# One written-out front program for a decoder block: position tables, projections and cross-attention setup together, with the first attention loads inside it

**Profiler page.** How to read it: one execution, slowest core, us unless ns; L and a number is a source line. 1 busy time by engine, 2 the same in 40 slices (tenths; PEclk the granted TensorE clock), 3 DMA queues, 4 the chain that set the end, 5 groups by cost and what they waited for, 6 DMA issues and landing times. The chain is left out here.

```text
span 1558.4 us, 19555 instructions
## 1 busy us (share of the span) xinstructions
PE 1333.0 (86%) x6324; PEld 604.3 (39%) x6324; DVE 869.3 (56%) x1245; ACT 834.8 (54%) x1004; POOL 665.7 (43%) x463
## 2 busy tenths in 40 slices
PE   2987369999999999996799993697999999999920
PEld 0433112222222222222355543564666666666610
DVE  1332348888888888884354543674434433433436
ACT  0766059999999999994465551001222222222237
POOL 0322047777777777773443521201333333333222
PEclk7999669999999999998898995589999999999965
DMA  4788592247226432233221101941111111111155
GB/s 116 249 291 292 163 364 75 69 101 248 75 69 236 112 76 69 72 81 92 89 68 54 41 1 41 369 167 52 48 45 45 48 45 48 45 45 48 38 173 163
DMA packets 118177, 176.10 MB, mean 113 GB/s; under 512 B 10433, under 2 KB 78694, under 8 KB 117542
## 3 DMA queue, kind: packets, MB, share of 16 engines
q1 hardware_dynamic: 109286, 154.99, 32.3%
q0 software_dynamic: 6816, 18.62, 3.8%
q10 hardware_dynamic: 1984, 1.30, 0.3%
HBM read 114.58 MB, written 60.29 MB: 112 GB/s over the span
## 5 line engine op out<-in xcount | busy, mean ns | idle before, releaser
L489 DVE TENSOR_TENSOR sa_probs<-sa_sum,sa_strips 128x1024 f32<-128x1024 f32 x352 | 413.4, 1219 | 93.1 <-PE sa_sum L441 73.0
L531 POOL TENSOR_TENSOR sa_probs<-sa_probs,sa_factors 128x1024 f32<-128x1024 f32 x160 | 381.1, 2382 | 152.5 <-ACT sa_probs L507 125.2
L513 ACT ACTIVATE sa_probs<-sa_probs 128x1024 f32<-128x1024 f32 (+1 forms) x256 | 341.3, 1373 | 7.9 <-DVE sa_probs L489 7.9
L453 PE MATMUL sa_o<-sa_probs,sa_v 128*32 128x512 f32 x2048 | 274.0, 607 | 2.8 <-POOL sa_probs L531 2.3
L1888 PE MATMUL xp_ps_h<-w,arena 128*128 x568 | 257.5, 596 | 1.2 <-ACT arena L1942 1.1
L1942 ACT ACTIVATE arena<-xp_ps_x 128x256 f32<-128x256 f32 x71 | 27.2, 383 | 377.1 <-PE xp_ps_x L1880 377.1
L441 PE MATMUL sa_sum<-sa_q,sa_k 97*128 97x512 bf16 x704 | 199.4, 387 | 31.5 <-DMA sa_v<-vpad 22.8
L1981 DVE TENSOR_TENSOR arena<-xp_ps_h,ffn_b 128x1024 f32<-128x1024 f32 x71 | 87.0, 1225 | 195.3 <-PE xp_ps_h L1888 195.3
L507 ACT ACTIVATE sa_probs<-sa_factor 128x1024 f32<-128x1024 f32 x160 | 163.1, 1020 | 44.6 <-PE sa_factor L441 44.6
L441 PEld LDWEIGHTS sa_sum<-sa_q,sa_k 97*128 97x128 bf16 x704 | 48.5, 98 | 273.6 <-DVE sa_probs L489 198.9
L1888 PEld LDWEIGHTS xp_ps_h<-w,arena 128*128 128x128 f32 x568 | 108.5, 191 | 108.6 <-issue 105.1
(11 more groups left out here) (212 smaller groups left out, 1431.1 us busy)
## 6 DMA issues: line engine op xcount, KB each, us to landing
sa_strips<-line SPq DMA_DIRECT2D x4, 3840.0 KB, 19.1
qstack<-qp_parts SPq DMA_DIRECT2D x96, 128.0 KB
kstack<-qp_parts SPq DMA_DIRECT2D x96, 128.0 KB, 2.0
sa_q<-qstack SPq DMA_DIRECT2D x16, 768.0 KB
sa_k<-kstack SPq DMA_DIRECT2D x16, 768.0 KB
vpad<-qp_v_out SPq DMA_DIRECT2D x16, 512.0 KB, 3.4
sa_v<-vpad SPq DMA_DIRECT2D x16, 512.0 KB
oT<-sa_o_out SPq DMA_DIRECT2D x32, 256.0 KB, 2.4
```

The costliest lines, as they stand in the source:

```text
L453: last = nc.tensor.matmul(ps_o[n % 2][32 * h:32 * h + 32, :], v[m % 2][:, jt, 32 * h:32 * h + 32], probs[s % RING][:, h, :], start=(jt == ...
L489: nc.vector.tensor_tensor(probs[s % RING][:, 2 * half:2 * half + 2, :], ps_sum[sums_before(s, half) % 2][:, :, :], strips[hg % 2][:, 2 * h ...
L513: nc.scalar.activation(probs[s % RING][:, 0:heads, :], probs[s % RING][:, 0:heads, :], ACT.Exp, scale=0.25).then_inc(exp_done, 1)
L531: nc.gpsimd.tensor_tensor(probs[s % RING][:, 2:4, :], probs[s % RING][:, 2:4, :], factors[hg % 2][:, :, c1 - CH:c1][:, :, ::-1], ALU.mult) ...
```

**Starting point.**

| what | before |
| --- | --- |
| median of three runs | 1557.99 us |
| profiled execution: its time / its span | 1560.55 us / 1558.4 us |
| PE busy | 1333.0 us (86%) |
| DVE busy | 869.3 us (56%) |
| ACT busy | 834.8 us (54%) |
| POOL busy | 665.7 us (43%) |
| DMA queue q1 | 154.99 MB, 32.3% of 16 engines' span |
| HBM read / written | 114.58 MB / 60.29 MB |

**Reference program.**

```python
# self-attention; B, S, D = 4, 1024, 256; 16 heads of 16
table = jax.vmap(_fir_fft, in_axes=(0, None))(coeffs, linspace(0, 1, 128)).T      # 128 x 4
idx = round(abs(i - j) / (S - 1) * 127)
pos_bias = jnp.einsum('ijf,hf->hij', table[idx], Wpos)
q, k, v = jnp.split(jnp.einsum('bsd,ed->bse', x, Wqkv), 3, axis=-1)
logits = jnp.einsum('bihd,bjhd->bhij', q, k) * scale + pos_bias[None]
out = jnp.einsum('bhij,bjhd->bihd', jax.nn.softmax(logits, axis=-1), v)
x = _layernorm(x + out.reshape(B, S, D) @ Wout.T)
# cross-attention: its keys and values come from the context alone
k2, v2 = split(ctx @ Wkv.T)
...
```

**Patch.** position_tables and project_qkv become one block, front, in which every engine's program is written out for all 8 chunks. k comes ahead of q in a chunk. Each bf16 part is stored once, and the loads of self_attention fetch it once for each slot, so a load of four heads is 14 transfers where it was 4. The matrix products of the bias line and of the cross-attention setup are put between the units of chunks 1 to 6, in the two PSUM banks of v (SPARE_IN). The q, k, v of m = 0 and 1, the strips and the factors of the first head group are loaded during the front; their tiles are allocated ahead of both blocks. The largest norms are spread over partitions by a product with the identity and one with ones, where GpSimd's partition_all_reduce was used. The shift row of k is written from the front instead of from self_attention through HBM. GpSimd still computes the low parts. The second attention program, which runs on a flag, has the same new loads.

```diff
@@ new helpers @@
+def part_rows(stack, hg, b, row, n):
+    return bass.AP(stack.tensor, (hg // 2) * ((NORM_ROW + 1) * 8 * T) + (hg % 2) * (4 * T) + b * S + row * 8 * T,
+                   [[8 * T, n], [T, HPG], [1, S]])
+def load_slots(eng, stack, rows, parts, hg, b, done):
+    for slot, part in enumerate(parts):
+        eng.dma_start(rows[slot * HD:(slot + 1) * HD, :, :], part_rows(stack, hg, b, part * HD, HD)).then_inc(done, 16)
...
+def load_heads(eng, io, sa, m):
+    hg, b, i = m // B, m % B, m % 2
+    q, k, v, loaded = sa["q"][i], sa["k"][i], sa["v"][i], sa["loaded"][i]
+    load_slots(eng, io["qstack"], q, Q_PARTS, hg, b, loaded)
+    eng.dma_start(q[ROWS:ROWS + 1, :, :], part_rows(io["qstack"], hg, b, NORM_ROW, 1)).then_inc(loaded, 16)
+    load_slots(eng, io["kstack"], k, K_PARTS, hg, b, loaded)
+    rows = io["vpad"].rearrange("(b j p) (g c) -> b g p j c", j=JT, p=P, c=P)
+    eng.dma_start(v[:, :, :], rows[b, hg]).then_inc(loaded, 16)
+HEAD_LOADS = 16 * (2 * SLOTS + 2)
...
+SPARE = ("line0", "line1", "line2", "line3", "keys0", "keys1", "gram0", "gram1", "values0", "values1",
+         "image0", "image1", "norm0", "norm1", "top", "shift")
+SPARE_IN = {(1, 0): ("line0", "line1"), (1, 1): ("line2", "line3"), (2, 0): ("keys0", "keys1"),
+            (2, 1): ("gram0", "gram1"), (3, 0): ("values0", "values1"), (3, 1): ("image0", "image1"),
+            (4, 0): ("norm0", "norm1"), (5, 0): ("top",), (6, 0): ("shift",)}
+def front(nc, io, cc, cs, sa):
...
+            sp.dma_start(w[:, :, D:2 * D], wT[:, :, D:2 * D]).then_inc(wk_loaded, 16)
+            sp.dma_start(x[0][:, :, :], xT[:, :, 0:CH]).then_inc(x_loaded[0], 16)
+            sp.dma_start(members[:, :], io["members"]).then_inc(wk_loaded, 16)
+            sp.dma_start(w[:, :, 0:D], wT[:, :, 0:D]).then_inc(w_loaded, 16)
+            sp.dma_start(w[:, :, 2 * D:3 * D], wT[:, :, 2 * D:3 * D]).then_inc(w_loaded, 16)
+            sp.dma_start(x[1][:, :, :], xT[:, :, CH:2 * CH]).then_inc(x_loaded[1], 16)
+            load_cross_constants(sp, io, cc, cs)
+            def store(c):
                 for u in range(4):
+                    dst = (io["kstack"] if u < 2 else io["qstack"])[u % 2]
                     for part, ready in ((0, hi_done), (1, mid_done), (2, lo_done)):
                         sp.wait_ge(ready, 4 * c + u + 1)
+                        sp.dma_start(dst[part * P:(part + 1) * P, bass.ts(c, CH)],
+                                     parts[u][:, part, :]).then_inc(unit_stored[u], 16)
+                    if u >= 2:
+                        sp.wait_ge(root_done, 2 * c + u - 1)
                         sp.dma_start(dst[NORM_ROW * 8:NORM_ROW * 8 + 8, bass.ts(c, CH)],
+                                     norms[u - 2][:, :]).then_inc(unit_stored[u], 16)
                 for n in range(2):
+                    sp.wait_ge(v_copied, 2 * c + n + 1)
                     rows = io["vpad"][bass.ds(c * CH + n * 2 * P, 2 * P), :]
                     sp.dma_start(rows.rearrange("(t p) e -> p t e", p=P),
                                  v_out[n][:, :, :, :].rearrange("p t h e -> p t (h e)")).then_inc(v_stored[n], 16)
+                if c + 2 < NCH:
+                    sp.dma_start(x[c % 2][:, :, :], xT[:, :, bass.ts(c + 2, CH)]).then_inc(x_loaded[c % 2], 16)
+            store(0)
+            store(1)
+            sp.wait_ge(spare_drained, use["line3"] + 1)
+            sp.dma_start(io["line"], line[:, :]).then_inc(line_stored, 16)
+            store(2)
+            load_heads(sp, io, sa, 0)
+            sp.wait_ge(factor_done, 1)
+            sp.dma_start(io["factor_line"], factor).then_inc(factor_stored, 16)
+            sp.wait_ge(line_stored, 16)
+            load_strips(sp, io, sa["strips"], 0).then_inc(sa["strips_loaded"][0], 16)
+            store(3)
+            sp.wait_ge(factor_stored, 16)
+            load_factors(sp, io, sa["factors"], 0).then_inc(sa["factors_loaded"][0], 16)
+            store(4)
+            load_heads(sp, io, sa, 1)
+            for c in range(5, NCH):
+                store(c)
             for u in range(4):
+                sp.wait_ge(unit_stored[u], per_unit[u] * NCH)
             for n in range(2):
+                sp.wait_ge(v_stored[n], 16 * NCH)
         def _(pe):
+            def small_tables():
+                pe.wait_ge(small_loaded, 48)
+                nc.tensor.matmul(ps_n[0][:TAPS, :H], coeffs[:, :], wpos[:, :], start=True, stop=True).then_inc(table_mm, 1)
+                pe.wait_ge(table_done, 1)
+                nc.tensor.matmul(ps_n[1][:RES, 0:H], ramp[:, :], combined[:, :], start=True, stop=True)
+                nc.tensor.matmul(ps_n[1][:H, P:P + RES], combined[:, :], ramp[:, :], start=True, stop=True
+                                 ).then_inc(table_mm, 1)
+            def fill(name):
+                kind, k, out = name.rstrip("0123"), int(name[-1]) if name[-1].isdigit() else 0, spare(name)
+                if use[name] >= 2:
+                    pe.wait_ge(spare_drained, use[name] - 1)
+                if kind == "line":
+                    pe.wait_ge(onehot_loaded, 16)
+                    last = nc.tensor.matmul(out[:H, :], table[:, :], onehot[:, k * 512:(k + 1) * 512], start=True, stop=True)
...
+            def unit(c, u):
+                if c >= 1:
+                    pe.wait_ge(sq_done, 4 * (c - 1) + u + 1)
+                    pe.wait_ge(rest_done, 4 * (c - 1) + u + 1)
+                for k in range(KT):
+                    last = nc.tensor.matmul(ps_u[u][:, :], w[:, k, column[u]:column[u] + P], x[c % 2][:, k, :],
+                                            start=(k == 0), stop=(k == KT - 1))
+                last.then_inc(qk_ready, 1)
...
+            def fills(c, at):
+                for name in SPARE_IN.get((c, at), ()):
+                    if at == 0 and c >= 1:
+                        pe.wait_ge(v_copied, 2 * (c - 1) + use[name] % 2 + 1)
+                    fill(name)
+            def values(c, n):
+                if c >= 1:
+                    pe.wait_ge(v_copied, 2 * (c - 1) + n + 1)
+                if spares_before(c) >= 1:
+                    pe.wait_ge(spare_drained, spares_before(c))
...
+            small_tables()
+            pe.wait_ge(wk_loaded, 32)
+            for c in range(NCH):
+                pe.wait_ge(x_loaded[c % 2], 16 * (c // 2 + 1))
+                unit(c, 0)
+                fills(c, 0)
+                unit(c, 1)
+                if c == 0:
+                    pe.wait_ge(table_done, 3)
+                norm(c, 0)
+                if c == 0:
+                    pe.wait_ge(w_loaded, 32)
+                unit(c, 2)
+                fills(c, 1)
+                norm(c, 1)
+                unit(c, 3)
+                norm(c, 2)
+                if c == NCH - 1:
+                    key_bound()
+                values(c, 0)
+                norm(c, 3)
+                if c == NCH - 1:
+                    spread_bound()
+                values(c, 1)
         def _(act):
+            for dst, name in ((coeffs, "coeffs"), (wpos, "wposT"), (ramp, "ramp")):
+                act.dma_start(dst[:, :], io[name]).then_inc(small_loaded, 16)
+            act.dma_start(onehot[:, :], io["onehot"]).then_inc(onehot_loaded, 16)
             def finish(c, u):
+                act.wait_ge(rest_done, 4 * c + u + 1)
                 nc.scalar.activation(parts[u][:, 1, :], rest[u][:, :], ACT.Copy).then_inc(mid_done, 1)
+                if u >= 2:
                     act.wait_ge(norm_ready, 4 * c + u + 1)
+                    nc.scalar.activation(norms[u - 2][:, :], ps_n[u % 2][0:8, :], ACT.Sqrt).then_inc(root_done, 1)
+            for c in range(NCH):
                 for u in range(4):
                     act.wait_ge(qk_ready, 4 * c + u + 1)
+                    if c >= 1:
+                        act.wait_ge(unit_stored[u], per_unit[u] * c)
                     nc.scalar.activation(parts[u][:, 0, :], ps_u[u][:, :], ACT.Copy).then_inc(hi_done, 1)
                     nc.scalar.activation(squares[u][:, :], ps_u[u][:, :], ACT.Square).then_inc(sq_done, 1)
                     if u >= 1:
                         finish(c, u - 1)
                 finish(c, 3)
+                if c == 1:
+                    act.wait_ge(spare_drained, use["line3"] + 1)
+                    nc.scalar.activation(factor, line[:, :], ACT.Exp, scale=0.25).then_inc(factor_done, 1)
+            act.wait_ge(kmax_mm, 2)
+            nc.scalar.activation(k_top[:, 2:3], ps_u[1][:, 0:1], ACT.Sqrt).then_inc(kmax_done, 1)
         def _(dve):
...
+            for c in range(NCH):
+                if c == 2:
+                    set_constants()
+                subtract(c, 0)
+                drains(c, 0)
+                subtract(c, 1)
+                key_peak(c, 0)
+                subtract(c, 2)
+                drains(c, 1)
+                key_peak(c, 1)
+                if c == NCH - 1:
+                    dve.wait_ge(peak_done, 2 * NCH)
```

(182 more changed lines are left out.)

249 lines of the change are left out of this document (68 added, 181 removed).

**Outcome.** Change in run time: -3.6%.

The changed kernel takes 1501.37 us (median; 1498.85 to 1509.13) against 1557.9 us of the kernel before in the same job: a ratio of 0.9635, 95% interval 0.9612 to 0.9659, so 56.5 us less. The profiled execution is the slowest of the four (1509.13 us, span 1507.3 us); its span is 51.1 us shorter than the one profiled before.

A forecast was written before the change was run, and what follows sets the result against it. Serial stages and stores of parts bound the first 214 us; 128 us of TensorE's front, 13 for loads, about 4 of end and 7 to values give near 152 instead of 214.27, saving 62: 1495 us, range 1474 to 1514.

The forecast's parts named there:

- Chunks at TensorE's pace: Projection: with the stores of parts halved, a chunk falls from 15.5 us to the pace of TensorE.
- TensorE's own work: Front: about 10 us of start, 119 us of products, some 4 us of bias line, less about 5 us: 128 us.
- the 119 us taken for projection and setup: Front: TensorE's busy time in the 165 us window holding projection and cross-attention setup, taken as its work.
- the 5 us taken off for a slow clock: Front: about 5 us of slow clock subtracted in the sum that gives 128 us.
- The loads inside the projection: Chunks 2 to 5: some 10 MB of first loads join four chunks' stores in the same queue, adding 13 us.
- 67 us of transfers against 51 us of TensorE: Chunks 2 to 5: about 20 MB of loads and stores take 67 us where TensorE needs 51.
- the 300 GB/s: Chunks 2 to 5: the rate, roughly 300 GB/s, assumed for about 20 MB of first loads and stores.
- Last stores and block end: After the projection: about 4 us, which puts the first scores near 145 us.
- scores to values: Start of self-attention: with strips and factors present, first values product some 7 us after the scores, near 152 us.
- No term behind the first values product: Rest of the kernel: instructions stay, later loads in more pieces while the other buffer is in use; no time added.
- The feared way to a slower kernel: Loads block SyncE's stores, and 14 loads for 4 delay later head groups 4 us each: 1570 us; slower 0.02.

**Why the prediction was right, and which of its terms were off.**

**The main cause.** The kernel got faster mainly because TensorE no longer waits in the serial stages around the projection. In the profiled executions its first product of the projection starts at 10.42 us instead of 35.27, the way from its last product to the first scores of self-attention is 5.0 us instead of 38.8, and the first values product follows the scores after 8.0 us instead of 17.4: 68.0 us in all. The projection gives 16.2 us of it back (139.1 us instead of 122.8). With all of the change but with as many stores of parts as before (the loads still by slot) the kernel took 1525.5 us, 32.6 us less than the 1558.1 of before in its job; with the halved stores alone 1547.6 us, 11.5 us less; with both 1501.4 us, 56.5 us less. The merged stages are thus the larger part, and 12.4 us come only when the two are together. With the extra stores in the changed kernel the first scores came 23.9 us later: 14.9 us up to TensorE's last product of the projection, where its stalls grew from 17.0 to 28.1 us, and 9.0 us behind it, in which SyncE was still issuing stores. So the halved stores free both the transfer engines and SyncE.

**What each part is worth in the changed kernel.** Undone one at a time: stores doubled again 1525.5 us (24.1 more), position tables in their own block 1521.5 (20.1), cross-attention setup behind the last chunk 1514.3 (12.9), first loads at the start of self-attention 1510.7 (9.3). They add up to 66.4 us, more than the 56.5 of the whole. The parts aren't independent: the stalls of 17.0 us shrank to 10.9 us when the projection started later, and went when the loads were taken out.

**Chunks at TensorE's pace: right.** A chunk without stalls and with one small product more (102.03 to 114.89 us) takes 12.9 us where a chunk took 15.5 on average. In the kernel before, the trace puts SyncE's issuing beside the bytes as what held a chunk back: of the 15.9 us from one chunk's first store to the next one's (74.02 to 89.95 us) SyncE spent 14.3 us on issuing 29 transfers, at a transfer share of 0.88 (60 to 140 us), and TensorE waited for the input x, whose load stood last in that row. The two weren't tried apart:

```profile
81.77 5.88 SPq L180 DMA_DIRECT2D kstack<-qp_parts  x12
...
89.05 0.61 SPq L197 DMA_DIRECT2D qp_x<-xT  x1
...
94.99 5.37 PE L231 MATMUL qp_ps<-qp_x,qp_w 128*128 128x512 f32 x8 [2.19 <-DMA qp_x<-xT]
```

The halved stores inside the old loop reach 13.7 us only. There TensorE waits 0.90 us in seven of eight chunks for ScalarE's squares, which come behind a table load of 1283 ns that starts only when the chunk's first unit is there; 6.3 us in eight chunks is the 0.8 us a chunk between the two. The old loop makes 16 such loads in its chunks (two a chunk), the written-out program four up to 150 us. A kernel with the table loads alone removed was not run. The Trainium skill, "ScalarE: Activation LUTs", section "What ACT_TABLE_LOAD costs", gives about 1283 ns for such a load whatever the set; the traces agree with 1283 ns.

**TensorE's own work, predicted to end near 128 us without the loads: right.** With the first loads taken out of the projection its last product ends at 128.05 us, and TensorE is busy for 116.85 of the 117 us before. That the sum meets it to 0.1 us is in part luck: the 119 us taken for projection and setup held 2.7 us of the first scores products, and the 5 us taken off for a slow clock came from no row. The projection started at 11.1 us in that run, where 10 was predicted.

**The loads inside the projection, 13 us added: the term that was too small.** The prediction held 67 us of transfers against 51 us of TensorE and took 13 us of the difference of 16, without a reason for the 3. The trace has 68 us of full transfer engines at 303 GB/s (60 to 128 us), with 51.0 us of TensorE busy in them and 17.0 us of stall. The clock comes on top: after each of the two stalls four products take 3.78 us where they take 1.98 at the full clock. Together, 149.50 - 128.05 = 21.4 us, the loads cost 8 us more than predicted. That the 300 GB/s came out is luck: inside these 68 us the rate was 150 GB/s (70 to 75 us) as well as 420 (80 to 84 us), with full engines at both.

That the first loads cause the stalls is shown: without them in the projection the stalls were gone. How they do it is shown in part. With the strips issued from ScalarE's queue instead, TensorE still stalled for 15.0 us, at the same share of 1.05, and the kernel took 1506.2 us; so that the strips share SyncE's queue isn't the reason. The heads were still loaded through that queue, the stores of k were still issued behind all these loads, and a kernel with the stores ahead of them was not run. There is room beside the full window: the share is 0.62 before it and 0.63 behind it. The Trainium skill, "DMA: Bandwidth & Descriptors", section "Issuing engines are not separate DMA queues", says that transfers from all issuing engines end up on the same 16 engines; by that rule the second queue brings nothing, and the run agrees.

**Last stores and block end 4 us, scores to values 7 us: near.** They measured 5.0 and 8.0 us. With the loads' term this puts the first values product at 162.5 us in the profiled execution, not at 152, which is 51.7 us earlier than before instead of 62. The profiled execution is the slowest of four; the median moved by 56.5 us, to 1501.4, against the forecast 1495 and inside the range of 1474 to 1514.

**No term behind the first values product: right.** From there to the end it is 1344.1 us before and 1344.8 us after. The feared way to a slower kernel, 14 transfers in place of 4 for every set of heads delaying the later ones, didn't happen: they load while TensorE works on the other buffer. Where nothing hides them they do cost: with the halved stores alone the scores came 16.7 us after the start of self-attention instead of 11.9.

**Open.** Executions of the changed kernel spread over 10 us (1498.85 to 1509.13), with granted clocks of 0.919 to 0.925, more than the differences between some of the kernels here, and the first product of the projection started anywhere from 10.42 to 12.40 us in kernels with the same start. The worth of a single part is therefore good to a few us only. The first loads, moved back, cost 4.2 us up to the first values product by the traces and 9.3 us by the medians; which of the two is nearer the truth wasn't settled.

**What to carry to other kernels.**

Look for the stages in which the busiest engine only waits (start, reductions to a single number, the end of a block, first loads), and put them inside a stage where it works; here 68 us went and 16 came back. Before loads are put into a running stage, add up what the transfer engines already carry there: they were at a share of 0.62 before the loads and 1.05 with them, and each load past that is paid by a stall and by a slower clock behind it. What is stored twice in order to be read simply is the first thing to take out, since it frees the room; the price is a slower read, which should then be hidden. Count an issuing engine's transfers as well as the bytes: 29 a chunk at about half a microsecond each filled nearly the whole chunk before the change.

**What the runs showed of the hardware that was not expected.**

- The same 2 MB of heads come more slowly in 128 KB pieces of 16 partitions than in pieces of 96 partitions: 160 GB/s against 228 GB/s, each with the transfer engines full and with about as many packets (2046 and 2002). Whether the number of pieces, the fewer partitions or the repeated reading of one part is the reason wasn't tried. The strips, in rows of 7.5 KB, run at 400 to 430 GB/s in the same trace. Full engines therefore don't say how many bytes move: in the changed kernel they were full at 145 to 170 GB/s as well as at 430.
- GpSimd's reduction over partitions shows 0.35 to 0.38 us of work, but its next step started 9.1 us (before: 174.84 to 183.92) and 8.0 us (setup put back) after its start. In the kernel before, this alone was nearly a quarter of the 38.8 us from the projection to the first scores. The traces don't tell whether the reduction or the start of the step behind it takes the time: the other reduction of the kernel before had its result used by ScalarE 0.4 us after its shown start, 4.6 us after its input was ready (160.22 to 164.82).
- After a stall of 10.9 us and after one of 6.1 us TensorE was at its lower level (1.2 of 2.4 GHz; granted clock 0.50), so that its next norm product took 0.59 us instead of 0.38. In the kernel before, two shorter waits went differently: after 2.19 us the same eight products took 5.37 us (granted clock 0.70 from 95 to 98 us), after 2.33 us they took 3.67 us (1.00 from 127.7 to 131 us).
